# Attention block: which probability tiles VectorE adds in each half of a head

**Trace summary.** One profiled execution on the slowest core, in us unless ns is written; L12 is line 12 of the kernel. 1 busy time (PEld: TensorE's weight loads), 2 busy tenths in 40 slices (PEclk: granted clock), 3 DMA queues, 4 the chain that ended last, 5 costly groups with the idle time before them and its releaser, 6 DMA issues.

```text
span 4617.4 us, 67601 instructions
## 1 busy us (share of the span) xinstructions
PE 4362.3 (94%) x25656; PEld 2583.8 (56%) x25656; DVE 3253.9 (70%) x4408; ACT 2180.8 (47%) x3539; POOL 2723.8 (59%) x1215
## 2 busy tenths in 40 slices
PE   7999999999999999999999999969999897999898
PEld 5455454454554544545545445447777675777665
DVE  5877778778777787787787877546666455666455
ACT  5445444444444444444444444435666344666442
POOL 2767667667676676676776767834454332454332
PEclk7999999999999999999999999989999998999999
DMA  2000000000000000000000000010000100000001
GB/s 77 8 11 7 14 11 5 11 15 7 11 13 8 11 5 11 15 7 11 13 8 11 6 16 5 2 60 1 1 1 1 38 1 19 1 1 1 0 1 37
DMA packets 81402, 55.75 MB, mean 12 GB/s; under 512 B 48532, under 2 KB 71016, under 8 KB 81128
## 3 DMA queue, kind: packets, MB, share of 16 engines
q1 hardware_dynamic: 81128, 51.92, 4.2%
HBM read 30.66 MB, written 4.19 MB: 8 GB/s over the span
## 4 chain that ended last, share of the span: by engine, by line
POOL 46%; PE 20%; issue 20%; ACT 6%; DVE 5%; POOLq 2%; DMA 1%; ACTq 0%; SPq 0%; DVEq 0%
POOL accp L760 42%; PE psum L1758 6%; POOL accp L756 3%; PE psum L1888 2%; PE psum L1804 2%; PE psum L1818 2%; ACT lp L1001 2%; PE psum L1901 2%; PE psum L1795 2%; POOL ug_l L817 1%; DVE hn_h L1421 1%; PE psum L1790 1%; DVE uf L1442 1%; POOLq L753 1%; ACT k_l L991 1%
## 5 line engine op out<-in xcount | busy, mean ns | idle before, releaser
L760 POOL TENSOR_TENSOR accp<-accp,prob 128x1024 f32<-128x1024 f32 x704 | 1767.5, 2511 | 492.4 <-ACT prob L925 413.9
L925 ACT ACTIVATE prob<-psum 128x1024 f32<-128x1024 f32 x1024 | 1020.2, 1024 | 1462.9 <-PE psum L1576 1384.2
L1188 DVE TENSOR_REDUCE mx<-psum 128x1 f32<-128x512 f32 x1984 | 1277.1, 685 | 346.6 <-PE psum L1543 297.7
L1588 PE MATMUL psum<-prob,vv 128*64 128x512 f32 x4096 | 992.3, 605 | 0.0
L1543 PE MATMUL psum<-kh,qh 64*128 64x512 f32 x2048 | 494.8, 473 | 56.7 <-DVE mx L1188 49.0
L1588 PEld LDWEIGHTS psum<-prob,vv 128*64 128x64 f32 x4096 | 248.6, 136 | 490.5 <-issue 424.1
L791 POOL TENSOR_TENSOR lp<-lp,lrcp 128x1024 f32<-128x1024 f32 x128 | 242.3, 1893 | 450.2 <-DVE lrcp L1348 450.2
L1543 PEld LDWEIGHTS psum<-kh,qh 64*128 64x128 f32 x2048 | 205.9, 185 | 523.6 <-DVE mx L1188 442.9
L1576 PE MATMUL psum<-nm,one 64*128 64x512 f32 x2048 | 428.9, 408 | 13.7 <-ACT prob L925 6.2
L1576 PE MATMUL psum<-qh,kh 64*128 64x512 f32 x2048 | 412.6, 391 | 0.0
L1576 PE MATMUL psum<-qh,kl 64*128 64x512 f32 x2048 | 412.2, 391 | 0.0
(11 more groups left out here) (217 smaller groups left out, 6812.8 us busy)
## 6 DMA issues: line engine op xcount, KB each, us to landing
kl<-kl SPq DMA_DIRECT2D x64, 256.0 KB, 3.8
wqk<-L_attn_Wq SPq DMA_DIRECT2D x64, 64.0 KB, 2.0
rot_l<-const_rot SPq DMA_DIRECT2D x2, 2048.0 KB, 8.7
out<-lpT SPq DMA_DIRECT2D x32, 128.0 KB, 1.7
wqkv_l<-L_ffn_wqkv SPq DMA_DIRECT2D x4, 768.0 KB, 9.9
w_l<-L_ffn_w SPq DMA_DIRECT2D x4, 618.0 KB
wqk<-L_attn_Wk SPq DMA_DIRECT2D x32, 64.0 KB, 2.0
wv_p<-L_attn_Wv SPq DMA_DIRECT2D x16, 128.0 KB, 2.2
```

Of the source, the lines that this page charges most:

```text
L760: pool.tensor_tensor(acc_p[cp][:], first[:], prob[kt % PRING][:], ALU.add).then_inc(pool_sum, 1)
L925: act.activation(prob[t % PRING][:], psum[:, S_BANK + 2 * (t % 2):S_BANK + 2 * (t % 2) + 2, :].rearrange("p a b -> p (a b)"), ACT.Exp, sca ...
L1188: dve.tensor_reduce(mx4[:, e, qt, c:c + 1], ps, AX_X, ALU.max).then_inc(ring_free, 1)
L1588: mm = pe.matmul(psum[j * DH:(j + 1) * DH, O_BANK, :], vv[:, kt, s * DH:(s + 1) * DH], prob[t % PRING][:, j * T:(j + 1) * T], start=(kt == ...
```

**Starting point.**

| what | value |
|---|---|
| time, median of 3 runs (lowest to highest) | 4617.21 us (4609.65 to 4619.05) |
| the profiled execution: its time / its span | 4619.22 us / 4617.4 us |
| granted TensorE clock of the core, mean | 0.976 |
| busy: PE, DVE, ACT, POOL | 94%, 70%, 47%, 59% |
| exponentials (L925) | 1024 of them, 1024 ns mean, the first at 108.9 us, the last at 3009.6 us |
| GpSimd additions of `prob` to `acc_p` (L760) | 704 of them, 2511 ns mean |
| VectorE additions to `acc_d` (L1211), and copies (L1213) | 128 with a median of 1531 ns, 64 with a median of 994 ns |
| VectorE maxima (L1188) | 1984 of them, 685 ns mean |

**Reference program.**

```python
q, k, v = heads(x @ Wq + bq), heads(x @ Wk + bk), heads(x @ Wv + bv)   # B=2, 16 heads, N=2048, 64 wide
pattern = einsum('bhid,bhjd->bhij', k, q) / sqrt(64)
prob = softmax(pattern, axis=-2)            # over i, the keys
out = einsum('bhis,bhid->bhsd', prob, v)
x = x + ga * (concat(out) @ Wo + bo)
```

**Change tried.** VectorE adds the tiles 3, 7, 11 in both halves before. After, it adds 3, 7, 11 in the first half and 1, 5, 11 in the second. GpSimd adds what is left, so that its first addition in the second half reads the tiles 0 and 2, where it read 0 and 1. The number of additions of each engine is unchanged. The plan of TensorE is unchanged; the place of an addition in VectorE's order follows the product of the same tile with the values.

```diff
-SUM_DVE = (3, 7, 11)
-SUM_POOL = tuple(k for k in range(KT) if k not in SUM_DVE)
+SUM_DVE = ((3, 7, 11), (1, 5, 11))
+SUM_POOL = tuple(tuple(k for k in range(KT) if k not in tiles) for tiles in SUM_DVE)
 
 JOIN = -1
-POOL_SEQ = SUM_POOL[1:-1] + (JOIN,) + SUM_POOL[-1:]
-POOL_OPS = len(POOL_SEQ)
-DVE_OPS = len(SUM_DVE)
+POOL_SEQ = tuple(tiles[1:-1] + (JOIN,) + tiles[-1:] for tiles in SUM_POOL)
+POOL_OPS = len(POOL_SEQ[0])
+DVE_OPS = len(SUM_DVE[0])
...
-                    for i, kt in enumerate(POOL_SEQ):
+                    for i, kt in enumerate(POOL_SEQ[cp]):
...
-                        first = acc_p[cp] if i else prob[SUM_POOL[0] % PRING]
+                        first = acc_p[cp] if i else prob[SUM_POOL[cp][0] % PRING]
...
-                    if kt in SUM_DVE:
-                        act.wait_ge(dve_sum, G * (CP * DVE_OPS) + OFF_DVE + cp * DVE_OPS + SUM_DVE.index(kt) + 1)
+                    if kt in SUM_DVE[cp % CP]:
+                        act.wait_ge(dve_sum, G * (CP * DVE_OPS) + OFF_DVE + cp * DVE_OPS + SUM_DVE[cp % CP].index(kt) + 1)
                     else:
-                        act.wait_ge(pool_sum, G * (CP * POOL_OPS) + OFF_POOL + cp * POOL_OPS + pool_used(kt))
+                        act.wait_ge(pool_sum, G * (CP * POOL_OPS) + OFF_POOL + cp * POOL_OPS + pool_used(cp % CP, kt))
...
-                kt = SUM_DVE[j]
+                kt = SUM_DVE[cp][j]
...
-                            if kt in SUM_DVE:
-                                add_sum(G, cp, SUM_DVE.index(kt))
+                            if kt in SUM_DVE[cp]:
+                                add_sum(G, cp, SUM_DVE[cp].index(kt))
```

More of the change, by code:

```diff
@@ L416, in adaln_block, with pool_used @@
         OFF_S, OFF_POOL, OFF_DVE, OFF_RING = STEPS, CP * POOL_OPS, CP * DVE_OPS, RING_PAIR
-        def pool_used(kt):
-            return 1 if kt == SUM_POOL[0] else POOL_SEQ.index(kt) + 1
+        def pool_used(cp, kt):
+            return 1 if kt == SUM_POOL[cp][0] else POOL_SEQ[cp].index(kt) + 1
         def phase_end(eng, phase):
```

**Estimate beforehand.** The prediction took TensorE, 94% busy in the attention, as setting the pace, stopped by VectorE's maxima before a ring bank comes free. Gain 1.10 less price 0.5 us, times 31 heads, gave 19 us less: 4598 us, range 4577 to 4619 us.

**After the run.** The kernel needs nearly the same time, 0.3% less.

The kernel after takes 4604.17 us (median of 9 runs, 4597.7 to 4605.47), the kernel before 4617.21 us (median of 9, 4609.34 to 4621.96): a ratio of 0.997, 95% interval 0.9961 to 0.9978, or 13.0 us less. The profiled execution of after took 4604.39 us, its span 4602.6 us, 14.8 us less than before.

The account below looks back on a forecast made before the run.

Parts of the forecast that it names:

- The gain: Second half of a head: tile 5's addition ahead of the inversion ends TensorE's stop before the next couple, 1.10 us a head.
- ScalarE's 2.28 us: ScalarE's wait for tile 7's addition: no second gain, as TensorE needs that tile's exponential only after its own stop.
- The price: Second half: tile 1's copy, waiting for GpSimd's first addition, starts six maxima 0.6 us late; charged 0.5 us a head.
- 0.54 forecast: Copies seem to wait for GpSimd: an earlier copy ended 0.54 us after the GpSimd addition did.
- Won in each of the 31 heads that carry maxima: The 1.10 us from moving tile 7's addition was claimed for every one of the 31 heads with maxima.
- tile 5's addition has slack behind it: Second half, ahead of the inversion: the additions of tiles 5 and 11 were claimed to have slack, so no charge.
- the way to the other side: Copy costs TensorE 0.6 us; tile 5's held addition delays inversion and maxima 1 us: about 4630 us; slower by over 0.2%: 0.14.
- The sum: Whole kernel: (1.10 - 0.5) x 31 = 19 us less, 4598 us.

**Why the prediction was right in direction, and where its size was off.**

The main cause of the measured outcome: in the second half of a head (the second 1024 of its queries) VectorE inverts the first half's sum for 3.4 us, and behind it, before the change, it made tile 7's addition, which took 3.21 us because a GpSimd addition was running (1.2 us without one). The maxima that free TensorE's PSUM banks came after that, and TensorE stood 1.10 us. With tile 5 in its place, the addition lies ahead of the inversion and the stop is gone. Moving that tile alone took the kernel from 4616.1 to 4584.2 us. The change gave a good part of this back by also moving the copy from tile 3 to tile 1; that alone took it from 4616.1 to 4629.8 us.

- **The gain, forecast as 1.10 us a head: right.** The half-head became 1.1 to 1.2 us shorter where only tile 7 was moved. That the banks and not the exponential's buffer were the cause is shown from both sides: with tile 7 alone moved, a reciprocal of 3.35 us in the old place, which nobody waits for, brought a stop of 1.7 us in half of the heads and 1.1 us in the others, and 4637.7 us; ScalarE held for 1.9 us ahead of the exponential that had waited left the kernel at 4588.1 us. The forecast that ScalarE's 2.28 us weren't a second gain holds.
- **The price, forecast as 0.5 us a head: right.** The copy was held until 0.56 us behind a GpSimd addition (0.54 forecast), TensorE stood 0.43 us and the half-head grew by 0.47 us. With GpSimd idle at that time (two of its additions cut to 16 columns, which leaves most of tiles 0, 2 and 3 out of the sum) the same copy took 0.68 us instead of 1.65, and the whole kernel 4582.0 us. This agrees with the Trainium skill, SBUF — State Buffer, section "Who interferes with whom": VectorE and GpSimd share one pair of SBUF ports, a copy between SBUF tiles can want it too, whoever issues first holds it for its whole instruction and the other is blocked until then; an addition with two SBUF inputs contends as well, a reduction never does. In the traces of the kernels before and after the maxima, which read PSUM, took 671 to 694 ns each whatever GpSimd did.
- **"Won in each of the 31 heads that carry maxima": wrong in one.** The forecast was that every head that makes maxima for a next one wins. In the head that also turns the next batch's input, tile 7's addition came only behind the maxima and held nothing up, so there was no gain to take, and TensorE already waited 3.54 us for what VectorE does behind the inversion. Tile 5's addition, held to 3.13 us by GpSimd, started the inversion 1.8 us later, and the wait grew to 5.29 us: 1.79 us lost where 0.6 us was to be won. The forecast's step that failed is thus that tile 5's addition has slack behind it. This is the chain that was named as the way to the other side; it was put down for all heads and occurs in this one. In the others the inversion started later too, 1.05 us in odd heads (where GpSimd held tile 5's addition to 2.17 us) and 0.5 us in even ones (1.53 us), but the 3.21 us of tile 7's addition behind it were gone, and that covered it. The last head, for which neither a gain nor a price was forecast, lost 0.4 us: the copy at tile 1 held GpSimd's addition beside it to 2.80 us instead of 2.40, and GpSimd sets the pace there.
- **The sum: 19 us forecast, 13.0 us measured.** By the trace, 30 heads gave 0.64 us each, 19.3 us. The two heads that differ took 2.2 us back and the rest of the attention, mostly first halves, which the change doesn't touch, 0.9 us, which leaves 16.2 us; by the stretches measured above the attention is 16.0 us shorter. Ahead of the attention 1.3 us were won and behind it 2.3 us lost, in code that is the same. What sets the last 2 us between the profiled spans' 14.8 and the medians' 13.0 isn't explained; runs of the kernel before spread over 13 us and those of the kernel after over 8, and with tile 7 alone moved the two runs with a mean granted clock of 0.976 took about 8 us more than the two with 0.978 (4588.8 and 4587.5 against 4581.0 and 4579.3 us).

**What to carry to other kernels.**

When an engine off the busiest path both frees buffers and does side work, place the side work by the order in which it frees: ahead of a long instruction whose input is late, not between that instruction and the next release. Of two waits that one instruction causes, price the one whose waiter is next on the pacing engine; the larger one (here 2.28 us on ScalarE) may be worth nothing. When a change moves several tiles, cost each move by itself: here one was worth 32 us and the other cost 14. And price the odd head by its own order of work: the one in which the moved addition had not stood in the way lost 1.8 us.

**What the runs showed of the hardware that was not expected.**

How long an addition takes depended on a fraction of a microsecond in its start. The VectorE addition issued 0.25 us behind a GpSimd addition took 3.21 us; the one issued in the 0.16 us gap between two GpSimd additions took 1.23 us, and the GpSimd addition behind it 3.35 us instead of 2.4. GpSimd's additions follow each other with gaps of 0.16 us, and VectorE, while it waited, got its turn at the first such gap in the cases looked at: tile 5's addition was issued at 1527.12, GpSimd's ended at 1528.21 and its next began at 1528.37, and VectorE's ended at 1529.29 while GpSimd's was stretched to 3.18 us. So a waiting VectorE instruction lost less than one GpSimd addition of 2.4 us here: the longest addition of VectorE in any of these kernels took 3.45 us, 2.2 us more than one that wasn't held.
